# A ViT tower on one core: the main phase on packed 192-feature contractions, stack transfers issued part by part, and two transfers moved to ScalarE's queue

**Trace summary.** How to read it: one execution, slowest core, us unless ns; L and a number is a source line. 1 busy time by engine, 2 the same in 40 slices (tenths; PEclk the granted TensorE clock), 3 DMA queues, 4 the chain that set the end, 5 groups by cost and what they waited for, 6 DMA issues and landing times.

```text
span 2077.1 us, 48511 instructions
## 1 busy us (share of the span) xinstructions
PE 1924.9 (93%) x16688; PEld 1726.1 (83%) x16688; DVE 1421.9 (68%) x4631; ACT 774.2 (37%) x1921; POOL 594.2 (29%) x1550
## 2 busy tenths in 40 slices
PE   7999389999898989898989989898989899999997
PEld 7999368888787878787878878787878788888876
DVE  7211258888686868686877868686868777788743
ACT  0000134444343444343444434344434344444431
POOL 2000123333232333232333323233323233333320
PEclk9999689999999999999999999999999999999977
DMA  7777111111111111111111111111111111111100
GB/s 279 251 250 243 48 42 45 47 48 48 35 48 49 48 41 48 34 49 49 48 49 41 47 35 48 49 48 40 48 35 49 49 48 49 38 48 48 44 15 9
DMA packets 135650, 134.49 MB, mean 65 GB/s; under 512 B 18961, under 2 KB 130321, under 8 KB 131217
## 3 DMA queue, kind: packets, MB, share of 16 engines
q1 hardware_dynamic: 121266, 121.61, 20.0%
q10 hardware_dynamic: 14144, 9.64, 1.4%
HBM read 53.21 MB, written 19.27 MB: 35 GB/s over the span
## 4 chain that ended last, share of the span: by engine, by line
PE 81%; issue 4%; ACT 2%; DVE 1%; SPq 1%; POOL 0%; DMA 0%; POOLq 0%; DVEq 0%
PE X L623 15%; PE Y L639 11%; PE X L615 10%; PE W L615 9%; PE X L633 8%; PE Z L730 8%; PE X L629 5%; PE W L667 5%; PE W L607 5%; PE Z L740 2%; PE Y L633 2%; ACT ynT L865 1%; PE Z L804 1%; SPq L535 0%; SPq L539 0%
## 5 line engine op out<-in xcount | busy, mean ns | idle before, releaser
L558 POOL TENSOR_TENSOR rstd<-vare,mhalf 98x2 f32<-98x2 f32 x128 | 88.1, 689 | 1034.3 <-DVE vare L1008 1034.3
L879 ACT ACTIVATE probs<-Y 98x490 f32<-98x490 f32 (+1 forms) x512 | 246.6, 535 | 209.8 <-PE Y L639 209.8
L1030 DVE TENSOR_REDUCE mx<-X 98x4 f32<-98x784 f32 x192 | 186.5, 971 | 176.0 <-PE X L633 173.3
L567 POOL TENSOR_TENSOR hold<-mhalf 98x1 f32<-98x1 f32 x640 | 143.1, 224 | 404.7 <-ACT probs L879 354.5
L569 POOL TENSOR_SCALAR_AFFINE_SELECT probs<-probs 98x294 f32<-98x294 f32 x512 | 227.2, 444 | 0.0
L629 PE MATMUL X<-maskn,ident 98*98 98x196 bf16 (+3 forms) x768 | 131.7, 278 | 88.9 <-issue 63.8
L730 PE MATMUL Z<-probs,vaug 98*32 98x196 f32 (+1 forms) x3072 | 186.4, 299 | 3.2 <-POOL probs L569 3.2
L623 PE MATMUL X<-xnT,w 97*96 97x196 f32 (+1 forms) x1024 | 184.9, 333 | 0.0
L623 PEld LDWEIGHTS X<-xnT,w 97*96 97x96 f32 (+1 forms) x1024 | 169.8, 166 | 4.8
L633 PEld LDWEIGHTS X<-kstack,qstack 96*98 96x98 bf16 x1536 | 130.9, 132 | 44.6 <-issue 35.2
L730 PEld LDWEIGHTS Z<-probs,vaug 98*32 98x32 f32 x3072 | 113.6, 111 | 57.8 <-issue 20.4
(11 more groups left out here) (127 smaller groups left out, 3787.4 us busy)
## 6 DMA issues: line engine op xcount, KB each, us to landing
qstack<-qparts SPq DMA_DIRECT2D x384, 73.5 KB, 2.6
kstack<-kparts SPq DMA_DIRECT2D x384, 73.5 KB, 2.6
xts<-xt SPq DMA_DIRECT2D x24, 1152.0 KB, 5.4
ha<-h_tokens SPq DMA_DIRECT2D x64, 147.0 KB
out<-res SPq DMA_DIRECT2D x64, 147.0 KB
h_tokens<-hos ACTq DMA_DIRECT2D x96, 96.0 KB, 3.7
xts<-xe SPq DMA_DIRECT2D x8, 1152.0 KB, 5.6
wraw<-wtok SPq DMA_DIRECT2D x5, 576.0 KB, 6.1
```

Of the source, the lines that this page charges most:

```text
L567: nc.gpsimd.tensor_tensor(hold[:, n:n + 1], mhalf[:, 0:1], mhalf[:, 1:2], ALU.subtract)
L879: nc.scalar.activation(probs[:, g, bank, 0:USED[bank]], Y[0:TB, bank, 0:USED[bank]], ACT.Exp).then_inc(sem["cexp"], 1)
L1030: nc.vector.tensor_reduce(mx[:, 1, 4 * g:4 * g + 4].rearrange("p (a b) -> p a b", a=2), X[0:TB, 0:2, 0:2 * T].rearrange("p a (h j) -> p a ...
```

**Timings so far.**

| what | value |
|---|---|
| time, median of 3 runs | 2079.9 us (2078.52 to 2080.44) |
| profiled execution | 2079.17 us, span 2077.1 us |
| PE / PEld busy | 1924.9 us (93%) / 1726.1 us (83%) |
| DVE / ACT / POOL busy | 1421.9 (68%) / 774.2 (37%) / 594.2 us (29%) |
| chain that ended last | PE 81%, issue 4%, ACT 2%, DVE 1% |

**Task.**

```python
h = tok(x)                       # patches of 5 shifted copies @ W + b
h = h + attn(layernorm(h))       # 12 heads of 16, scores + q @ rel_emb, causal softmax, w_proj
h = h + ffn(layernorm(h))
# ffn: gate = softmax(relu(x @ Wg1 + bg1) @ Wg2 + bg2), top 2 of 3 experts, weights softmaxed again
#      q, k = split(x @ Wqk + bqk); expert e has 64 features: e = 0 passes q through a 3-tap convolution
#      ys[e] = causal_softmax(q_e k_e^T / 8) @ (x @ Wv[e] + bv[e]); out = (ys * w_e) @ Wp + bp
```

**Modification.** Contractions over 192 features use rows 0 to 127 or 64 to 191 in a 128-row matmul and the other 64 rows in a second one, on the lower or the upper half of the array's rows; the two-token-block projections and the q, k and FFN projections issue the 64-row matmuls of the two halves next to each other. Biases move from the row of ones to ScalarE's affine copies, to GpSimd additions and to tables made once. FFN queries and keys lie on 64 rows per expert without zeros; two transfers carry parts of expert 2 across the halves.

```diff
-                def natural(to, xT, w, width):
-                    for b in range(2):
-                        for half in range(2):
-                            mm = nc.tensor.matmul(to[0:TB, b * width:(b + 1) * width],
-                                                  xT[0:contract(half), half, b * TB:(b + 1) * TB],
-                                                  w[0:contract(half), half, :], start=(half == 0), stop=(half == 1))
+                def whole_part(to, rows, stationary, moving, start):
+                    k = main_of(rows)
+                    return mm_add(to, stationary[k], moving[k], start=start)
+                def side_part(to, rows, stationary, moving):
+                    k = 1 - main_of(rows)
+                    return mm_add(to, stationary[k][rows], moving[k][rows], stop=True)
+                def two_blocks(xT, w, done):
+                    for b, rows in enumerate((LOW, HIGH)):
+                        whole_part(W[0:TB, b, 0:D], rows, block_rows(xT, b), w, True)
+                    for b, rows in enumerate((LOW, HIGH)):
+                        side_part(W[0:TB, b, 0:D], rows, block_rows(xT, b), w).then_inc(sem[done], 1)
...
# f1: FFN key-side scores
-                    for e in range(E):
-                        key_scores(e, fkp[:, k, e, :], (fq2 if e == 2 else fq01)[:, k, :])
+                    for e, b, key, queries in ((0, 0, fk01[LOW, k, FIRST], fq01[LOW, k, WHOLE]),
+                                               (1, 0, fk01[HIGH, k, FIRST], fq01[HIGH, k, WHOLE]),
+                                               (0, 1, fk01[LOW, k, LAST_ROWS], fq01[LOW, k, LAST_ROWS]),
+                                               (1, 1, fk01[HIGH, k, LAST_ROWS], fq01[HIGH, k, LAST_ROWS]),
+                                               (2, 0, across[LOW, k], fqk2[LOW, k, WHOLE]),
+                                               (2, 1, fqk2[HIGH, k, LAST_ROWS], across[HIGH, k])):
...
# a2: q and k projections
+                    sides = (LOW, LOW, HIGH, HIGH)
+                    for c in range(4):
+                        whole_part(to[c], sides[c], weights[c], x, c % 2 == 0)
+                    for c in (0, 2, 1, 3):
+                        mm = side_part(to[c], sides[c], weights[c], x)
...
# weighted sums: four heads, one per group of 32 columns, in three rounds
-                    for j in range(3):
-                        h = 3 * g + j
-                        rows = slice(32 * (h % 4), 32 * (h % 4) + 2 * HD)
+                    for b in range(2):
+                        for i in range(4):
+                            h = 4 * r + i
...
+                            mm = mm_add(Z[32 * i:32 * i + 2 * HD, bank, at + b * TB:at + T], vaug[:, k, b, h, :],
+                                        probs[:, h // 3, pb, col:col + T - b * TB], start=(b == 0), stop=(b == 1))
```

Attention's query-side scores go in four groups of three heads over two X banks (before three groups of four over three banks), so W has two banks. On SyncE's queue the twelve stack transfers wait part by part; ScalarE issues the two transfers across and the one of the maxima:

```diff
-                        wait_ready(sp, st, "q_lo", A)
-                        for b, part in enumerate((0, 0, 0, 1, 1, 2)):
...
+                        stacks(st, 0, "qk_hi")
+                        stacks(st, 1, "qk_mid")
+                        stacks(st, 2, "qk_lo")
...
+                    wait_ready(act, st, "f2_ready", DE)
+                    act.dma_start(across[LOW, k], fqk2[HIGH, k, FIRST]).then_inc(across_in[k], 16)
+                    act.dma_start(across[HIGH, k], fqk2[LOW, k, LAST_ROWS]).then_inc(across_in[k], 16)
```

ScalarE applies both norms (VectorE before), and GpSimd splits the maxima into bf16 parts (VectorE before) and adds the output biases. y1, y2 and cp (transposes and projection of the attention's output) move from stage C, at the end of a step, to stage DE in the next one. TensorE's order in a step:

```diff
-b0 e2 a1 f1 a2 c0 d1 b1 c1 f2 p0 c2 b2 p1 c3 f3 p2 d2 p3 f4 b4 y1 e1 y2 e1_rest cp
+y1 b0 c0 y2 a1 b1 e2 f1 cp a2 c1 b2 f2 d1 c2 b3 f3 d2 c3 bt p0 p1 f4 p2 e1
```

More of the change, by code:

```diff
@@ new lines @@
+    proj_ps=2, h2_ready=1, var2_ready=1, rstd2_ready=1, xn2_ready=1, xn2T_ps=1, xn2T_ready=1, fqk_ps=2, fvg_ps=2,
+    f2_ready=1, fq_ready=1, fz_read=1, fv_ready=1, gl_ready=1, conv_ready=1, h2b_ready=1,
+    gmax_in=1, gexp=1, top_in=1, texp=1, w_ready=1, fs_ps=2, fmaxn=4, fm_parts=1, fmT_ps=1, fmT_ready=1, fst_ps=1,
+    fexp=2, fmasked=2, comb_ps=1, comb_ready=1, combT_ps=1, combT_ready=1, fin_ps=2, res_ready=1)
+OWN = dict(norm=4, norm2=4, dev=2, dev2=2, max=6, fmax=4, comb=2, conv=2, gate=3, gate2=9, yn=1, top=2)
@@ L230, in vit_tower, with packed @@
         init = semaphore("init")
[L231 to L237, removed]
+        INITS = 7
+        def packed(name):
+            both = tables[:, CT[name]].rearrange("p (k n) -> p k n", k=2)
+            return both[:, 0, :], both[:, 1, :]
+        wqk, wv, wproj, fqk, fvg, wp = (packed(name) for name in PACKED)
+        rel = tables[:, CT["rel"]]
         ident = w128[:, C128["ident"]]
@@ L263, in vit_tower @@
         corner_out = semaphore("corner_out")
-        h_in = [semaphore(f"h_in{k}") for k in range(QUAD)]
+        h_in = [semaphore(f"h_in{k}") for k in range(2)]
+        hr_in = [semaphore(f"hr_in{k}") for k in range(2)]
+        across_in = [semaphore(f"across_in{k}") for k in range(2)]
+        pb_ps = semaphore("pb_ps")
         stack_in = [semaphore(f"stack_in{k}") for k in range(QUAD)]
@@ new lines, in _ @@
+                    dve.wait_ge(consts_ready, 16)
+                    for n in range(PARTS):
+                        one = w128[0:PARTS, C128["ident"].start + n:C128["ident"].start + n + 1]
+                        if n == 0:
+                            nc.vector.tensor_scalar(fvgb16[:, :], split16[:, 0, :], one, None, ALU.mult
+                                                    ).then_inc(consts_ready, 1)
+                        else:
+                            dve.wait_ge(consts_ready, 16 + n)
+                            nc.vector.scalar_tensor_tensor(out=fvgb16[:, :], in0=split16[:, n, :], scalar=one,
+                                                           in1=fvgb16[:, :], op0=ALU.mult, op1=ALU.add
+                                                           ).then_inc(consts_ready, 1)
@@ L472, in vit_tower @@
         rstd2 = sb("rstd2", [TB, 2])
+        shift2 = sb("shift2", [TB, 2])
         vare2 = sb("vare2", [TB, 2])
[L474 to L478, removed]
+        xnT = sb("xnT", [128, 2, T])
+        xn2T = sb("xn2T", [128, 2, T])
+        ynT = sb("ynT", [128, 2, T])
+        combT = sb("combT", [128, 2, T])
+        parts = sb("parts", [DH, 2, PARTS, 4 * T], BF16)
+        qksum = sb("qksum", [DH, 4 * T])
+        qkrest = sb("qkrest", [DH, 4 * T])
         qstack = sb("qstack", [STACK + PARTS, QUAD, HEADS, T], BF16)
-        mx = sb("mx", [TB, 2, HEADS])
+        mxb = sb("mxb", [TB, 4, 9])
+        mx = sb("mx", [TB, HEADS])
+        negative = sb("negative", [TB, 2, HEADS])
         mrest = sb("mrest", [TB, 2, HEADS])
         mT = sb("mT", [PARTS * HEADS, 2, T], BF16)
-        probs = sb("probs", [TB, H6 * 2 // 3, 2, 3 * T])
+        probs = sb("probs", [TB, 4, 2, 3 * T])
         yT = sb("yT", [128, 3, T])
@@ L486, in vit_tower @@
         yn = sb("yn", [TB, 2, D])
-        fq01 = sb("fq01", [128, 2, T])
-        fq2 = sb("fq2", [128, 2, T])
+        fk01 = sb("fk01", [128, 2, T])
+        fqk2 = sb("fqk2", [128, 2, T])
+        across = sb("across", [128, 2, TB])
         conv_t = sb("conv_t", [ED, T])
         gl = sb("gl", [TB, 2, E, GATE])
-        gate = sb("gate", [TB, 12, 2, E])
+        gate = sb("gate", [TB, 9, 2, E])
         gs = sb("gs", [TB, 8, 2])
@@ L516, in _, with tokens, load_hr, stacks @@
             def _(sp):
+                def tokens(st, stage):
+                    return h_dram[st.image(stage)].rearrange("(b g) c d -> (g c) b d", b=2)
                 def load_h(st):
[L519 to L522, removed]
+                    k = st.slot(NEXT, 2)
+                    wait_ready(sp, st, "xn_ready", NEXT, back=2)
+                    sp.dma_start(ha[:, k], tokens(st, NEXT)).then_inc(h_in[k], 16)
+                def load_hr(st):
+                    k = st.slot(C, 2)
+                    wait_ready(sp, st, "h2_ready", C, back=2)
+                    sp.dma_start(hr[:, k], tokens(st, C)).then_inc(hr_in[k], 16)
+                PAIRS = list(enumerate(zip((0, 0, 0, 1, 1, 2), (0, 1, 2, 0, 1, 0))))
+                def stacks(st, part, ready):
+                    k, j = st.slot(A, QUAD), st.slot(A, 2)
+                    wait_ready(sp, st, ready, A)
+                    for b, sides in PAIRS:
+                        for stack, its_part, at in zip((qstack, kstack), sides, (0, 2 * T)):
+                            if its_part == part:
+                                sp.dma_start(stack[b * HD:(b + 1) * HD, k], parts[:, j, part, at:at + 2 * T]
+                                             ).then_inc(stack_in[k], 16)
+                def store(st):
+                    k = st.slot(F, 2)
+                    wait_ready(sp, st, "res_ready", F)
+                    sp.dma_start(out[st.image(F)].rearrange("(b p) d -> p b d", b=2), res[:, k]
+                                 ).then_inc(res_out[k], 16)
                 load_h(Step(0, -1))
@@ new lines, in causal_c, with lows @@
+                def causal_c(st, g):
+                    causal(st, C, probs[:, g], "cexp", "cmasked", 2 * g)
```

(179 more changed lines are left out.)

724 lines of the change are left out of this document (352 added, 372 removed).

**Effect.** Run time went up by 1.9%.

The changed kernel took 2118.06 us (median of 4 runs, 2107.75 to 2122.17), against 2079.21 us before; the ratio is 1.019, with a 95% interval of 1.0151 to 1.023. It is slower beyond the noise, though whether by as much as 2% the interval leaves unclear; the forecast was 1890 us.

The account below looks back on a forecast made before the run. The prediction took TensorE to bound the kernel: 4.0 us saved per step less 1.2 us of new waits, net 2.8 us times 67 steps, is 190 us, giving 1890 us, range 1790 to 2000.

Parts of the forecast that it names:

- TensorE bounds the step: Main phase: TensorE sets the time, the chain of waits being almost wholly its work, in steps of 26.15 us.
- The saving, forecast as 4.0 us a step: TensorE per step: token projections 1.1 us, q and k 0.65, FFN scores 1.35, FFN projections 0.5, weighted sums 0.4.
- the two halves of the array's rows overlap: 64-row matmuls on opposite row halves run together; assumed, since the profile showed overlap only for other parts of the array.
- 1.1 us forecast for these projections: Three token projections at L615, 1.52 us each per step, were to lose a quarter of their time.
- The new waits, charged 1.2 us: Per step, new TensorE waits from norm, projections, convolution and a transfer now chained in one step, with ScalarE and GpSimd in order.
- 67 steps of 26.15 us: Main phase of about 1750 us divided by the 26.15 us step; multiplies the net 2.8 us saving to 190 us.
- The way to the other side: Surest route to a slower kernel: row halves do not overlap and the longer chain stalls each step 1.2 us; some 2150 us; slower 0.11.
- VectorE's relief and the earlier stack transfers: Less VectorE work and earlier stack transfers: off the path, so by themselves they bring nothing.

**Why the prediction was wrong.**

The main cause of the slower time: the new order leaves TensorE waiting 2.7 us more in every step, and the granted clock halves after such waits, which costs another 1.3 us in an ordinary step on average. Together these 4.0 us are more than the 2.3 us of work that the packing saved. The forecast had 4.0 us saved, 1.2 us of new waits and nothing for the clock.

Point by point:

- **TensorE bounds the step.** Right for the kernel before: 25.92 of 26.15 us busy in a full-clock step.
- **The saving, forecast as 4.0 us a step, was 2.3** (25.92 to 23.60 us busy, both at full clock). The assumption that the two halves of the array's rows overlap was right: away from a change, pairs of 64-row records follow each other every 0.16 us, like single 128-row ones. The price of the change was missing: from 128 to 64 rows or back, the first start comes after 0.25 us and the next after 0.24, where records of one kind follow every 0.16: about 0.17 us in all. The Trainium skill, TensorEngine Tiling (Array Packing), Key Properties, says that changing the tiling mode drains TensorE; the trace agrees in that each change costs these 0.17 us. With the rests of the three token projections run whole and in sequence, the stretch with two of them took 5.50 us as with pairs, and the third 0.15 us more: of the 1.1 us forecast for these projections, pairing gave 0.15. The full-clock step of the changed kernel goes to or from 64-row matmuls 13 times by its trace, the kernel before never; at 0.17 us each that is up to 2.2 us, an estimate, which could cover the 1.7 us that the saving fell short, but only the token projections were tried.
- **The new waits, charged 1.2 us, were 2.7** (0.23 to 2.96 us idle in a full-clock step). The prediction named the chain within a step, but priced it by a round sum, not by following it. Two ends were late: GpSimd's split of the attention maxima (behind its own 1.67 us operation and a VectorE operation that took 1.65 us beside it), and ScalarE's last exp (behind three transfer issues of 0.51, 0.61 and 0.78 us, which left ScalarE idle for 0.47 us ahead of the FFN values and 0.99 ahead of the exp). With SyncE issuing those transfers the kernel took 2059.5 us; with the split first as well, 2034.2; with the FFN values copied first on top, 1996.5, which is 0.9604 of the kernel before. TensorE's matmuls were the same in all of them.
- **The granted clock was not in the sum at all.** It fell from 0.97 to 0.92 between 1108 and 2000 us, and ordinary steps averaged 27.87 us where one at full clock takes 26.6. That this follows the waits and not the packed matmuls was shown on the old kernel: a wait of 2.5 us per step, with no matmul changed, made an ordinary step 8.0 us longer and brought the clock from 0.97 to 0.81 (360 to 2000 us). The Trainium skill, TensorE: Matmul & The Clock Gate, Part 1, says that the gate is set by how busy TensorE has been recently; the trace agrees.
- **67 steps of 26.15 us**, by which the net saving was multiplied, was a misreading of the base: at twelve of the 63 intervals between images the loop turns, and these took 34.1 us before (31.7 after); all 63 averaged 27.61 us. This part of the change was a gain, 2.5 us at each turn.

The sum, from the starts of the last residual addition: 44 ordinary steps 1.72 us longer each (26.15 to 27.87) are 76 us, twelve turns 2.5 us shorter each are 30 us, and the last seven intervals, where the pipeline empties, are 3 us shorter together; that leaves 43 us, by which the spans differ.

- **The way to the other side** was put down to row halves that do not overlap together with a stall of 1.2 us, at 2150 us. The time did end on that side. The halves overlap, but for the token projections the changes cost what the pairs save, so the effect there was as if they did not; and the stall was larger and brought the half clock with it. By the sums above, with the full 4.0 us saved the two would about have balanced; no run shows this.
- **VectorE's relief and the earlier stack transfers bring nothing by themselves**: none of TensorE's long waits in the changed kernel is for a norm or a stack transfer, so the traces do not speak against it; it was not tried alone.

What is left open: how the 122 us between the changed kernel and the best variant divide exactly between idle time and clock, because a TensorE at half clock also waits less (of the two waits that the changed kernel has at the end of a step, 1.5 and about 1 us, the second is seen 26 times and the first 58 times).

**What to carry to other kernels.**

When TensorE is busy for 99% of a step, work taken off it is a gain only as far as the other engines' in-order queues still deliver in time: follow each value that TensorE waits for through the queue of the engine that makes it, with the transfer issues counted as work of that engine. Price a new wait of the size seen here (1.5 to 2.5 us) at more than its length, because the clock may halve after it. Count the changes between 128-row and 64-row matmuls, here 0.17 us each, before counting what pairs save, and time a matmul group together with what follows it: the price can fall on the next group.

**What the runs showed that I had not expected.**

A small VectorE operation can be held by a GpSimd one: the maximum of pairs, 98 x 12, took as long as GpSimd's 784-column subtraction beside it, and 173 ns when that came later. After the change, and then with GpSimd splitting first (mean ns behind the busy time):

```profile
L681 POOL TENSOR_TENSOR parts<-qkrest,parts 96x784 bf16<-96x784 f32 x31 | 51.8, 1669 | 5.9 <-ACT parts L1070 5.9
L1260 DVE TENSOR_TENSOR mx<-mxb 98x12 f32<-98x12 f32 x31 | 51.2, 1653 | 1.1
```

```profile
L1260 DVE TENSOR_TENSOR mx<-mxb 98x12 f32<-98x12 f32 x32 | 5.5, 173 | 1.1
```

With the split first, the hold did not vanish but passed to the convolution's first operation, 393 to 1377 ns. A transfer between SBUF tiles held ScalarE's queue for 0.5 to 0.8 us. And one wait of 2.5 us cost 8.0 us of a step. Last, where matmuls of 128 and 64 rows alternate in short runs, pairs that fully overlap gained 0.15 us in three projections.
